# Two layers of attention on one core: the sets of ring tiles requested by GpSimd on its own DMA queue

## The chip, the cores and the metric

One core of one Trainium2 chip. The metric is the time of one execution in microseconds (us) on the device; less is better. The kernel before takes 4028.95 us, the median of 3 runs (4027.94 to 4029.24).

## The reference, cut to what matters

Two layers, each on 4 images of 32 x 32 tokens with 768 channels (12 heads of 64), everything in float32:

```python
def _L0_conv_ref(x, Wqkv, Wproj, bproj, rel_pos_h, rel_pos_w):
    ...
    q, k, v = (qkv[0], qkv[1], qkv[2])
    Rh = _get_rel_pos(H, rel_pos_h)
    Rw = _get_rel_pos(W, rel_pos_w)
    r_q = q.reshape(B * hn, H, W, hd)
    rel_h = jnp.einsum('bhwc,hkc->bhwk', r_q, Rh)
    rel_w = jnp.einsum('bhwc,wkc->bhwk', r_q, Rw)
    bias = rel_h[..., :, None] + rel_w[..., None, :]
    bias = bias.reshape(B * hn, S, S)
    scores = scale * jnp.einsum('bqc,bkc->bqk', q, k) + bias
    attn = jax.nn.softmax(scores, axis=-1)
    out = jnp.einsum('bqk,bkc->bqc', attn, v)
    ...
    return out @ Wproj + bproj
...
    x = x + _L0_conv_ref(_gn(x), ...)
    x = x + _L1_conv_ref(_gn(x), ...)
```

`_gn` is a group normalisation over 32 groups. The second layer differs in its weights and has a bias on queries, keys and values.

## The kernel before, in words

The five engines run programs of their own, written out by hand, and meet in semaphores. Each loops over the 8 pairs of layer and image (`lb`). An image goes through four stages: query and key tiles, the relative bias products and the value tiles (L529 to L531, L656), and then attention, head by head, and the projection (again L529 to L531).

Every operand is split into a high and a low part, so that a product is a sum of products of parts. Queries, keys and relative biases are split on the chip, stored to DRAM (`q_scratch`, `k_scratch`, `r_scratch`) and read back in the layouts that attention wants.

Attention takes the 12 heads in 6 pairs. A head has 8 steps, one for each block of 128 keys. In a step TensorE computes the scores of the block that lies two steps ahead (L577 and L579), one tile of row maxima for a later head (L558), and the product of probabilities and values of the step's own block (L592, L593, L598). ScalarE takes the exponential twice (L772, L775), VectorE subtracts to get the low part of the probabilities (L937) and reduces the maxima (L917).

The product at L577 reads a tile of the *ring*: 8 tiles of 128 x 1024, of which the even head of a pair has tiles 0 to 3 and the odd head tiles 4 to 7. A tile holds on its even partitions the head's queries (64 rows), and on odd ones bias rows by column (`REL_W`, 32 rows), bias rows by row (`REL_H`, 16 rows) and one row of maxima (`MAX_ROW`, which ScalarE's queue writes, L783). The four tiles of a head are a *set*. `load_set(e, p)` at L315 asks for one in five requests: the queries for all four tiles (L318, 1024 KB), and twice the column rows (L321) and the row rows (L313) of two tiles. Key blocks 0 to 3 use tiles 0 to 3 so; blocks 4 to 7 use the same tiles again, with only the 16 rows by row renewed: `next_bias_rows` (L324), which waits until the scores of two blocks are done (L326) and issues L313 for blocks 4 and 5, and later for 6 and 7. TensorE waits in `scores` for `set_loaded` ahead of blocks 0 and 2 and for `bias_loaded` ahead of 4 and 6.

All of these are requested by SyncE in one program order (`pair`, L371). So SyncE's order in a pair is: renewals for the even head and the sums of the odd head before; operands of the odd head's scores (L299 to L301); operands of maxima (L291 to L295); reciprocals of the pair before stored and loaded (L359, L368); wait for the even head's scores (L396) and the even set for the next pair; renewals for the odd head; operands of scores and of maxima for later heads; wait for the odd head's scores (L411) and the odd set. The first two sets of an image are requested at L483 and L494, after waits for the value stage (`v_dead`, L481 and L492), which uses the ring's memory before.

GpSimd (POOL) splits weights (`w_low`, L1142: 11 numbered 0 to 10 and one more per image), writes a block of ones (L1160) and takes the root for the normalisation (L1146). In the attention stage it has nothing to do until ScalarE has converted the projection's weights in the last pair (splits 9 and 10).

Of the kernel before, what the change touches and what calls it, by code (L numbers as in the profile page):

```python
# [5 lines left out]
F32 = mybir.dt.float32  # L6
# [6 lines left out]
LAYERS, B, HW, C = 2, 4, 32, 768  # L13
S = HW * HW
HEADS, HD = 12, 64
PAIRS = HEADS // 2
# [49 lines left out]
def two_layers(nc, x, wqkv, wproj, qk_bias, v_bias, proj_bias, by_row, by_col, code_max, code_score, member,  # L66
               result):
    with ExitStack() as ctx:
# [193 lines left out]
        def _(sp):  # L262
# [46 lines left out]
            def load_bias_rows(e, p, a, done):  # L309

                first = SET * e + 2 * (a % 2)
                rows = both_rows("r", p, e * HW + a * BH, BH).rearrange("r (a s) -> r a s", a=1)
                sp.dma_start(ring.bitcast(F32)[REL_H, first:first + 2, :], rows.to_broadcast([2 * BH, BB, S])).then_inc(done, 16)  # L313

            def load_set(e, p):  # L315
                dst = ring.bitcast(F32)[:, SET * e:SET * (e + 1), :]
                src = split_dram["q"][bass.ds(p, 1), e * HD:(e + 1) * HD, PART["q"][0], :].rearrange("a r s -> r a s")
                sp.dma_start(dst[CHANNELS], src.to_broadcast([HD, SET, S])).then_inc(set_loaded[e][0], 16)  # L318
                for i in range(2):
                    src = split_dram["r"][bass.ds(p, 1), (2 + e) * HW:(3 + e) * HW].rearrange("a (b r) l s -> (r l) (a b) s", b=BB)  # L320
                    sp.dma_start(dst[REL_W, 2 * i:2 * i + 2], src).then_inc(set_loaded[e][i], 16)  # L321
                    load_bias_rows(e, p, i, set_loaded[e][i])

            def next_bias_rows(e, p, n, a):  # L324

                sp.wait_ge(sc_done, STEPS * n + 2 * a - 2)  # L326
# [43 lines left out]
            def pair(lb, p, first=False, max_ahead=True, last=False):  # L370
                g = PAIRS * lb + p  # L371
                n = 2 * g

                next_bias_rows(0, p, n, 2)
                if not first:
                    odd_sums(lb, p - 1, g - 1)
                next_bias_rows(0, p, n, 3)
                if first:

                    sp.wait_ge(v_dead, CT * (lb + 1))  # L380
                    sp.sem_inc(gate, 1)
                    load_score_codes(1)
                load_score_ops(1, p)
                if not first:
                    load_sums(lb, p - 1, g - 1)
                if not last:

                    sp.wait_ge(max_done, STEPS * (n + 2))
                    sp.sem_inc(gate, 1)
                    load_max_ops(1, p + 1)  # L390
                if not first:
                    store_recips(lb, p - 1, g - 1)
                    load_recips(lb, p - 1, g - 1)
                if not last:

                    sp.wait_ge(sc_done, STEPS * (n + 1))  # L396
                    sp.sem_inc(gate, 1)
                    load_set(0, p + 1)

                next_bias_rows(1, p, n + 1, 2)  # L400
                even_sums(lb, p, g)
                next_bias_rows(1, p, n + 1, 3)
                if not last:
                    load_score_ops(0, p + 1)
                if max_ahead:

                    sp.wait_ge(max_done, STEPS * (n + 3))
                    sp.sem_inc(gate, 1)
                    load_max_ops(0, p + 2)
                if not last:  # L410
                    sp.wait_ge(sc_done, STEPS * (n + 2))  # L411
                    sp.sem_inc(gate, 1)
                    load_set(1, p + 1)
                else:

                    sp.wait_ge(pv_done, STEPS * (HEADS * lb + 6) + PROBS)
                    sp.sem_inc(gate, 1)
                    sp.wait_ge(copied, 16 * (lb + 2))
                    sp.sem_inc(gate, 1)
                    sp.dma_start(xT[:, :, :], state[bass.ds(lb + 1, 1)].rearrange("a (p m) s -> p (a m) s", p=P)).then_inc(x_loaded, 16)  # L420
                    load_chunk(lb, lb // B, QKV_CHUNKS + 2)
# [20 lines left out]
            with sp.Fori(0, LAYERS * B) as lb:  # L442
# [37 lines left out]
                load_chunk(lb, layer, 10)  # L480
                sp.wait_ge(v_dead, CT * lb + 2)  # L481
                sp.sem_inc(gate, 1)
                load_set(0, 0)  # L483

                sp.wait_ge(max_done, STEPS * (HEADS * lb + 1))
                sp.sem_inc(gate, 1)
# [4 lines left out]
                    sp.sem_inc(gate, 1)  # L491
                sp.wait_ge(v_dead, CT * lb + 4)  # L492
                sp.sem_inc(gate, 1)
                load_set(1, 0)  # L494
                pair(lb, 0, first=True)
                with sp.Fori(0, PAIRS - 3) as i:
                    pair(lb, i + 1)
# [638 lines left out]
        def _(pool):  # L1136
# [3 lines left out]
            def w_low(lb, j):  # L1140
                pool.wait_ge(wh_ready, CHUNKS * lb + j + 1)
                pool.tensor_tensor(wsplit(j % 2, 1), wraw[:, j % 2, :, :], wsplit(j % 2, 0), ALU.subtract).then_inc(ws_ready, 1)  # L1142

            def inverse_deviation(n):
                pool.wait_ge(norm_dve, 7 * n + 7)
                pool.tensor_tensor(grstd[:, :], gstat[:, 2:3], gstat[:, 3:4], ALU.pow).then_inc(norm_pool, 1)  # L1146
                pool.wait_ge(norm_pool, n + 1)
                pool.sem_inc(gate, 1)
# [3 lines left out]
            with pool.Fori(0, LAYERS * B) as lb:  # L1152
# [5 lines left out]
                pool.sem_inc(gate, 1)  # L1158
                ones = v_heads[:, :, 0:VH].bitcast(F32).rearrange("p h (t c) -> p h t c", c=HD + 1)[:, :, :, HD:HD + 1]
                pool.memset(ones.rearrange("p h t c -> p h (t c)"), 1.0).then_inc(ones_ready, 1)  # L1160
                for j in range(7, QKV_CHUNKS + 2):
                    w_low(lb, j)
                inverse_deviation(lb + 1)
                for j in range(QKV_CHUNKS + 2, CHUNKS):
# [58 lines left out]
```

## Time and profile before

| | |
|---|---|
| median of 3 runs | 4028.95 us |
| profiled execution, its own time | 4030.44 us |
| its span, first to last instruction | 4028.5 us |
| TensorE products busy | 3931.1 us (98%) |
| VectorE busy | 2765.5 us (69%) |
| ScalarE busy | 2081.7 us (52%) |
| GpSimd busy | 367.9 us (9%) |
| SyncE's and ScalarE's DMA queues, share of 16 engines' span | 62.3% and 0.3% |

The busy share is an average over an image's stages: VectorE is far busier in attention than in the other stages. The page lists the groups of instructions with the idle time before them and what ended it. The engine that is never idle for long sets the time, and what is to be looked for is the rest of its idle time: by which instruction, and waiting for whom. A DMA queue's row says when requests were issued; how long one took to land is asked for by its line.

### The profile page before, as it was taken

How to read it: one execution, taken by the hardware profiler on the slowest of the kernel's cores; microseconds unless marked ns; L12 is line 12 of the kernel's file. 1: busy time of each engine (PE TensorE's matmuls, PEld its weight loads, DVE VectorE, ACT ScalarE, POOL GpSimd, SP SyncE). 2: the span in 40 equal slices, each digit the busy share in tenths (PEclk: the TensorE clock that was granted, in tenths of full speed). 3: DMA queues.
4: the chain of work that ended last, by engine and by line, in shares of the span. 5: the costliest groups of instructions: out<-in, count | busy, mean ns of one | idle time of the engine just before them, and what ended most of it. 6: DMA issues, size and time to landing. Idle time of an engine off the chain costs nothing.

```text
span 4028.5 us, 58833 instructions
## 1 busy us (share of the span) xinstructions
PE 3931.1 (98%) x18916; PEld 3027.3 (75%) x18916; DVE 2765.5 (69%) x2861; ACT 2081.7 (52%) x2248; POOL 367.9 (9%) x119
## 2 busy tenths in 40 slices
PE   7999999999999999999999999999999999999998
PEld 6966689666886668866688667886678866788666
DVE  5388843887439874488754886548864589645985
ACT  2277622775327752277532775337752377423774
POOL 2100021001110011100111001110011100111001
PEclk9999999999999999999999999999999999999999
DMA  7666556665576655666556665566656666566665
GB/s 269 238 200 201 179 215 252 192 208 167 215 260 202 205 168 218 245 205 204 183 214 241 205 201 193 209 234 204 197 192 226 231 204 198 186 231 219 209 195 187
DMA packets 294844, 846.35 MB, mean 210 GB/s; under 512 B 67544, under 2 KB 143704, under 8 KB 272544
## 3 DMA queue, kind: packets, MB, share of 16 engines
q1 hardware_dynamic: 276144, 841.13, 62.3%
q10 hardware_dynamic: 18432, 1.60, 0.3%
q8 instruction: 174, 2.85, 0.3%
q14 instruction: 94, 0.77, 0.1%
HBM read 626.31 MB, written 235.14 MB: 214 GB/s over the span
## 4 chain that ended last, share of the span: by engine, by line
PE 78%; DMA 6%; ACT 5%; issue 5%; DVE 4%; SPq 2%; ACTq 1%; DVEq 0%; POOL 0%; POOLq 0%
PE ps L529 12%; PE ps L531 12%; PE ps L530 12%; PE ps L558 7%; PE ps L577 7%; PE ps L579 6%; PE ps L593 6%; PE ps L592 6%; PE ps L598 6%; PE ps L656 4%; ACT R L775 2%; DMA R<-r_scratch 2%; DVE R L937 2%; ACT p L772 1%; DMA recips_scratch<-rs 1%
## 5 line engine op out<-in xcount | busy, mean ns | idle before, releaser
L937 DVE TENSOR_TENSOR R<-p,R 128x1024 fp32r<-128x1024 f32 x768 | 951.5, 1240 | 221.9 <-ACT R L775 195.2
L772 ACT ACTIVATE p<-ps 128x1024 f32<-128x1024 f32 x768 | 789.9, 1028 | 520.6 <-PE ps L579 376.0
L917 DVE TENSOR_REDUCE nmax<-ps 128x1 f32<-128x1024 f32 x768 | 936.7, 1220 | 137.8 <-PE ps L558 131.8
L529 PE MATMUL ps<-R 128*128 128x512 f32 (+1 forms) x2880 | 1006.5, 349 | 14.4 <-DVE R L1017 8.7
L531 PE MATMUL ps<-R 128*128 128x512 f32 (+1 forms) x2880 | 1001.9, 348 | 0.0
L530 PE MATMUL ps<-R 128*128 128x512 f32 (+1 forms) x2880 | 1001.5, 348 | 0.0
L775 ACT ACTIVATE R<-ps 128x1024 fp32r<-128x1024 f32 x768 | 786.5, 1024 | 0.0
L1142 POOL TENSOR_TENSOR R<-wraw,R 128x1536 fp32r<-128x1536 f32 x97 | 360.9, 3720 | 3514.0 <-ACT R L763 3514.0
L529 PEld LDWEIGHTS ps<-R 128*128 128x128 f32 x2880 | 547.0, 190 | 94.0 <-DVE R L1017 9.5
L592 PE MATMUL ps<-R,V 128*65 128x512 f32 x1536 | 605.0, 394 | 10.9 <-ACT attn L763 8.6
L593 PE MATMUL ps<-R,V 128*64 128x512 f32 x1536 | 605.0, 394 | 0.0
L530 PEld LDWEIGHTS ps<-R 128*128 128x128 f32 x2880 | 547.0, 190 | 71.4
L531 PEld LDWEIGHTS ps<-R 128*128 128x128 f32 x2880 | 546.8, 190 | 68.9
L577 PE MATMUL ps<-R 128*128 128x512 f32 x1536 | 483.8, 396 | 22.7 <-DMA R<-r_scratch 14.3
L558 PE MATMUL ps<-R 128*128 128x512 f32 x1536 | 482.1, 395 | 4.1 <-DVE nmax L917 4.0
L598 PE MATMUL ps<-R,V 128*65 128x512 f32 x1536 | 480.0, 394 | 1.0
L579 PE MATMUL ps<-R 128*128 128x512 f32 x1536 | 477.5, 392 | 0.0
L577 PEld LDWEIGHTS ps<-R 128*128 128x128 f32 x1536 | 284.7, 188 | 142.3 <-ACT R L775 23.3
L579 PEld LDWEIGHTS ps<-R 128*128 128x128 f32 x1536 | 288.9, 188 | 65.9
L558 PEld LDWEIGHTS ps<-R 128*128 128x128 f32 x1536 | 278.3, 189 | 70.7 <-DVE nmax L917 18.3
L598 PEld LDWEIGHTS ps<-R,V 128*65 128x65 f32 x1536 | 207.3, 135 | 150.7 <-DVE R L937 4.9
L593 PEld LDWEIGHTS ps<-R,V 128*64 128x64 f32 x1536 | 206.8, 135 | 144.3 <-issue 1.2
(53 smaller groups left out, 2141.4 us busy)
## 6 DMA issues: line engine op xcount, KB each, us to landing
R<-q_scratch SPq DMA_DIRECT2D x96, 1024.0 KB, 6.7
R<-r_scratch SPq DMA_DIRECT2D x576, 128.0 KB, 4.9
wraw<-in_wqkv SPq DMA_DIRECT2D x75, 768.0 KB, 5.7
q_scratch<-R SPq DMA_DIRECT2D x48, 1024.0 KB, 4.7
k_scratch<-R SPq DMA_DIRECT2D x48, 1024.0 KB, 4.2
r_scratch<-R SPq DMA_DIRECT2D x48, 1024.0 KB, 5.3
R<-k_scratch SPq DMA_DIRECT2D x192, 256.0 KB, 3.9
R<-k_scratch SPq DMA_DIRECT2D x96, 512.0 KB, 4.6
```

The costliest lines, as they stand in the source:

```text
L529: pe.matmul(out, a[0], b[0], start=first, stop=False)
L530: pe.matmul(out, a[0], b[1], start=False, stop=False)
L531: return pe.matmul(out, a[1], b[0], start=False, stop=last)
L558: last = pe.matmul(dst[:, ks], Qm[e][:, j * P:(j + 1) * P], Km[e][:, ks], start=True, stop=True)
L577: pe.matmul(out, K1[e][:, ks], ring[:, SET * e + u % 4, qs], start=True, stop=False)
L579: last = pe.matmul(out, K2[e][:, ks], Q2[e][:, qs], start=False, stop=True)
L592: pe.matmul(ps[0:HD + 1, 6 + part, :], vh[:, u, :], Ph[u % PROBS][:, qs], start=(u == 0), stop=False)
L593: pe.matmul(ps[0:HD, 6 + part, :], vl[:, u, :], Ph[u % PROBS][:, qs], start=False, stop=False)
L598: last = pe.matmul(ps[0:HD + 1, 6 + half, :], vh[:, u, :], Pl[u % PROBS][:, qs], start=False, stop=(u == STEPS - 1))
L775: act.activation(Ph[u % PROBS], D(u % 2), ACT.Exp, scale=SCALE).then_inc(probs_ready, 1)
L917: dve.tensor_reduce(nmax[:, e, j:j + 1], D(1) if spare and j % 2 else D(2), AX_X, ALU.max, negate=True).then_inc(max_taken, 1)
L937: dve.tensor_tensor(Pl[u % PROBS], p32[:, u % 2, :], Ph[u % PROBS], ALU.subtract).then_inc(lo_ready, 1)
```

## The change

GpSimd asks for all sets. `load_set` moves from SyncE's program to GpSimd's, with its requests unchanged and in the same order. GpSimd asks for the first two sets of an image after the ninth weight split, behind waits for `v_dead` as before and for the stores of all split tiles, which SyncE's own order had covered; then, in a loop over five pairs and the two heads, it waits for the scores of the head that used the ring half and asks for the next set. SyncE keeps the renewals, the operands of scores and of maxima, the sums and the reciprocals; its wait for the even head's scores moves down, to stand ahead of the operands of the next pair's scores (L299).

```diff
@@ -391,27 +382,21 @@
                     load_recips(lb, p - 1, g - 1)
-                if not last:
-
-                    sp.wait_ge(sc_done, STEPS * (n + 1))
-                    sp.sem_inc(gate, 1)
-                    load_set(0, p + 1)
 
                 next_bias_rows(1, p, n + 1, 2)
                 even_sums(lb, p, g)
                 next_bias_rows(1, p, n + 1, 3)
                 if not last:
+
+                    sp.wait_ge(sc_done, STEPS * (n + 1))
+                    sp.sem_inc(gate, 1)
                     load_score_ops(0, p + 1)
                 if max_ahead:
 
                     sp.wait_ge(max_done, STEPS * (n + 3))
                     sp.sem_inc(gate, 1)
                     load_max_ops(0, p + 2)
-                if not last:
-                    sp.wait_ge(sc_done, STEPS * (n + 2))
-                    sp.sem_inc(gate, 1)
-                    load_set(1, p + 1)
-                else:
+                if last:
...
@@ -480,7 +465,6 @@
                 sp.wait_ge(v_dead, CT * lb + 2)
                 sp.sem_inc(gate, 1)
-                load_set(0, 0)
...
                 sp.wait_ge(v_dead, CT * lb + 4)
                 sp.sem_inc(gate, 1)
-                load_set(1, 0)
                 pair(lb, 0, first=True)
...
@@ -1141,6 +1124,24 @@
+            def load_set(e, p):
+                dst = ring.bitcast(F32)[:, SET * e:SET * (e + 1), :]
+                src = split_dram["q"][bass.ds(p, 1), e * HD:(e + 1) * HD, PART["q"][0], :].rearrange("a r s -> r a s")
+                pool.dma_start(dst[CHANNELS], src.to_broadcast([HD, SET, S])).then_inc(set_loaded[e][0], 16)
+                for i in range(2):
+                    src = split_dram["r"][bass.ds(p, 1), (2 + e) * HW:(3 + e) * HW].rearrange("a (b r) l s -> (r l) (a b) s", b=BB)
+                    pool.dma_start(dst[REL_W, 2 * i:2 * i + 2], src).then_inc(set_loaded[e][i], 16)
+                    load_bias_rows(e, p, i, set_loaded[e][i])
...
@@ -1158,7 +1159,26 @@
-                for j in range(7, QKV_CHUNKS + 2):
+                for j in range(7, QKV_CHUNKS):
+                    w_low(lb, j)
+
+                pool.wait_ge(v_dead, CT * lb + 2)
+                pool.sem_inc(gate, 1)
+                pool.wait_ge(stage_stored[0], 16 * NSTAGED // 2 * (lb + 1) + 16)
+                pool.sem_inc(gate, 1)
+                pool.wait_ge(stage_stored[1], 16 * NSTAGED // 2 * (lb + 1) + 16)
+                pool.sem_inc(gate, 1)
+                load_set(0, 0)
+                pool.wait_ge(v_dead, CT * lb + 4)
+                pool.sem_inc(gate, 1)
+                load_set(1, 0)
+                with pool.Fori(0, PAIRS - 1) as p:
+                    for e in range(2):
+
+                        pool.wait_ge(sc_done, STEPS * (HEADS * lb + 2 * p + e + 1))
+                        pool.sem_inc(gate, 1)
+                        load_set(e, p + 1)
+                for j in range(QKV_CHUNKS, QKV_CHUNKS + 2):
                     w_low(lb, j)
```

SyncE's program before, in the middle of a pair inside the loop over pairs, from the end of the reciprocals to the first renewal for the odd head:

```order
L396 ISA
L318 ISA [waits sc_done]
L318 DMA R<-q_scratch 64x4x1024
L321 DMA R<-r_scratch 32x2x1024
L313 REGISTER_ALU
L313 DMA R<-r_scratch 16x2x1024
L321 DMA R<-r_scratch 32x2x1024
L313 ISA
L313 DMA R<-r_scratch 16x2x1024
L326 REGISTER_ALU
L313 ISA [waits sc_done]
L313 DMA R<-r_scratch 16x2x1024
```

The last row is the renewal; the set's five requests stand ahead of it. The same place now (line numbers of the changed kernel, where L359 loads the reciprocals and L313 is the renewal):

```order
L359 DMA recip<-recips_scratch 64x1024 [waits rs_stored,an_ready]
L359 DMA recip<-recips_scratch 64x1024
L317 ISA
L313 ISA [waits sc_done]
L313 DMA R<-r_scratch 16x2x1024
```

The renewal follows the reciprocals directly. GpSimd's program at its new loop, for the even head, which before held nothing between the weight splits 8 and 9 (L1139 is the request for queries, L1142 that for rows by column, L1134 that for rows by row):

```order
L1139 ISA [waits sc_done]
L1139 DMA R<-q_scratch 64x4x1024
L1142 ISA
L1142 DMA R<-r_scratch 32x2x1024
L1134 REGISTER_ALU
L1134 DMA R<-r_scratch 16x2x1024
L1142 DMA R<-r_scratch 32x2x1024
L1134 ISA
L1134 DMA R<-r_scratch 16x2x1024
```

The same five requests stand behind a wait for scores alone.

## Rows read from the trace of the kernel before

**Rows 1.** The page, busy time by engine (us, share of the span, instructions)
```profile
PE 3931.1 (98%) x18916; PEld 3027.3 (75%) x18916; DVE 2765.5 (69%) x2861; ACT 2081.7 (52%) x2248; POOL 367.9 (9%) x119
```

**Rows 2.** Waits of TensorE: us in total, times, longest us
```profile
PE ps L577 <- DMA R<-r_scratch: 14.3, 12, 2.5
...
PE ps L577 <- ACT R L775: 5.8, 11, 0.7
```

**Rows 3.** Chain that ended last, around 864: start us, us, what
```profile
864.01 0.02 SPq L327
...
864.22 8.07 DMA R<-r_scratch
```

**Rows 4.** Timeline of TensorE: start us, us, what [idle before <-releaser]
```profile
872.41 0.72 PE L577 MATMUL ps<-R 128*128 128x512 f32 x2 [1.03 <-DMA R<-r_scratch]
```

**Rows 5.** Landing by line: L313 near 864.2 and near 869.8, then all of L318
```profile
DMA to landing us min/median/max: 8.1/8.1/8.1
DMA to landing us min/median/max: 2.9/2.9/2.9
DMA to landing us min/median/max: 5.4/6.7/7.6
```

**Rows 6.** Timeline of SyncE's queue, second image: start us, us to issue, request
```profile
746.83 0.65 SPq L318 DMA_DIRECT2D R<-q_scratch  x1
835.84 0.66 SPq L318 DMA_DIRECT2D R<-q_scratch  x1
858.45 1.15 SPq L368 DMA_DIRECT2D recip<-recips_scratch  x2
859.95 0.66 SPq L318 DMA_DIRECT2D R<-q_scratch  x1
863.12 1.67 SPq L313 DMA_DIRECT2D R<-r_scratch  x2
927.02 0.66 SPq L318 DMA_DIRECT2D R<-q_scratch  x1
```

**Rows 7.** Windows: stretch, us, busy by engine, clock, DMA share, GB/s
```profile
857.50:859.50 2.00, 2.00 (x10) 1.35 (x9) 0.98 (x1) 2.00 (x4) 0.00 (x0) 1.00 0.00 0
859.90:868.00 8.10, 7.79 (x35) 5.13 (x34) 7.59 (x7) 6.35 (x9) 0.00 (x0) 1.00 0.95 271
719.90:722.50 2.60, 2.60 (x13) 1.88 (x12) 2.58 (x4) 1.20 (x2) 0.00 (x0) 1.00 1.01 375
```

**Rows 8.** Waits of SyncE's queue: us in total, times, longest us
```profile
SPq L412 <- PE ps L579: 235.1, 40, 9.6
...
SPq L397 <- PE ps L579: 38.7, 8, 5.2
```

**Rows 9.** Landing of L783 on ScalarE's queue, 719.9 to 723, then 741 to 746
```profile
DMA to landing us min/median/max: 3.5/3.6/3.7
DMA to landing us min/median/max: 1.8/2.1/2.5
```

**Rows 10.** L1142, POOL's weight split, by duration: ns min/median/max
```profile
L1142 POOL TENSOR_TENSOR R<-wraw,R x97: 3417/3522/6517, 14.8 to 4002.6; 128x1536 fp32r<-128x1536 f32 x97
```

**Rows 11.** Timeline of SyncE's queue, the first set of the second image
```profile
691.00 0.67 SPq L318 DMA_DIRECT2D R<-q_scratch  x1
```

**Rows 12.** Timeline of TensorE, first score product of the second image
```profile
705.97 0.70 PE L577 MATMUL ps<-R 128*128 128x512 f32 x2 [0.43 <-issue]
```

**Rows 13.** Timeline of POOL, second image: weight splits 8 and 9
```profile
667.29 3.52 POOL L1142 TENSOR_TENSOR R<-wraw,R 128x1536 fp32r<-128x1536 f32 x1 [6.60 <-ACT R L763]
952.36 3.48 POOL L1142 TENSOR_TENSOR R<-wraw,R 128x1536 fp32r<-128x1536 f32 x1 [281.55 <-ACT R L763]
```

**Rows 14.** Window over one head: us, then PE, PEld, DVE, ACT, POOL busy
```profile
882.00:904.00 22.00, 22.00 (x97) 15.30 (x96) 20.02 (x21) 16.33 (x18) 0.00 (x0) 1.00 0.68 205
```

**Rows 15.** Chain that ended last, its longest pieces, beside split 9
```profile
954.14 2.79 DVE R L937
```

**Rows 16.** L937 by duration: ns min/median/max, first and last start us
```profile
L937 DVE TENSOR_TENSOR R<-p,R x768: 1209/1225/2793, 209.1 to 3960.0; 128x1024 fp32r<-128x1024 f32 x192
```

More of the change, by code:

```diff
@@ L313, in load_bias_rows @@
                 sp.dma_start(ring.bitcast(F32)[REL_H, first:first + 2, :], rows.to_broadcast([2 * BH, BB, S])).then_inc(done, 16)
[L315 to L322, printed above, removed]
             def next_bias_rows(e, p, n, a):
@@ L1142, in w_low, with both_rows, load_bias_rows @@
                 pool.tensor_tensor(wsplit(j % 2, 1), wraw[:, j % 2, :, :], wsplit(j % 2, 0), ALU.subtract).then_inc(ws_ready, 1)
+            def both_rows(what, p, first, count):
+                return split_dram[what][bass.ds(p, 1), first:first + count].rearrange("a r l s -> (a r l) s")
+            def load_bias_rows(e, p, a, done):
+                first = SET * e + 2 * (a % 2)
+                rows = both_rows("r", p, e * HW + a * BH, BH).rearrange("r (a s) -> r a s", a=1)
+                pool.dma_start(ring.bitcast(F32)[REL_H, first:first + 2, :], rows.to_broadcast([2 * BH, BB, S])).then_inc(done, 16)
+            def load_set(e, p):
[6 more added lines that the diff above has]
+                    load_bias_rows(e, p, i, set_loaded[e][i])
             def inverse_deviation(n):
```

## The prediction

> **What bounds the kernel now.** I read the page first. TensorE is busy for 98% of the span [rows 1], so moved requests can give back only what TensorE spends idle, and only where a DMA ends that idle time. TensorE's waits come next [rows 2]. One group concerns this change: the first score product of a key block (L577) waited 12 times, 14.3 us together and 2.5 us at most, for a transfer from `r_scratch`. The view has no other wait for a transfer that the change touches; L577's waits for ScalarE, 5.8 us, have other causes. So 14.3 us, 0.35% of the span, is the ceiling on a direct gain.
>
> The chain of waits around one of the 12 shows which transfer it is [rows 3]. SyncE waited for scores until 864.01 (L327), so it was not late; the renewal of bias rows (L313) that this wait released went out 0.2 us later and took 8.07 us to land; TensorE resumed at 872.41, after 1.03 us of waiting [rows 4]. The next renewal, of the same line and size, asked for at 869.8, landed in 2.9 us [rows 5]. The difference is what was ahead of it in the queue. SyncE's timeline [rows 6] has a whole set of ring tiles requested from 859.95 to about 864, itself behind the two `recip` requests at 858.45. During that stretch the DMA engines were at a share of 0.95; from 857.5 to 859.5 they moved nothing [rows 7]. The set could have run in that hole: sets follow each other at the pace of the heads, four in the 89.0 us from 746.83 to 835.84, 22.3 us each [rows 6], and 22.3 us after 835.84 is 858.1, some 2 us before 859.95. SyncE waits for scores ahead of an odd head's set 40 times (L412), but ahead of an even head's set only 8 times (L397) [rows 8]: 32 of 40 even sets are asked for late.
>
> **The change part by part.** *SyncE gives up the sets.* Twelve per image, five requests of some 0.65 us each, 0.66 us for the first [rows 6]. I put nothing on the issue time itself, since the renewal was released by TensorE's scores and not by SyncE [rows 3], and everything on what lies in the queue.
>
> *The renewals lose the set ahead of them.* At this stall the renewal had to land within 8.07 - 1.03 = 7.0 us [rows 3, 4]; at the longest, 2.5 us [rows 2], within 5.6 us, if it took as long. No request on POOL's queue is in the trace, so the landing beside one is bounded by 2.9 us, an idle queue, and 8.1 us, as now [rows 5]. The nearest row is ScalarE's queue beside a full queue of SyncE: four small requests at 720 to 722 landed in 3.5 to 3.7 us, with the DMA engines at a share of 1.01 [rows 7, 9], where such requests took 1.8 to 2.5 us at 742 to 744 [rows 9]. A second, full queue cost 1.5 us there. I take 2.9 + 1.5 = 4.4 us, inside both limits. All 12 waits go; I keep one mean wait, 14.3 / 12 = 1.2 us, as left over, because I have read the limit of one alone.
>
> *POOL's requests: are they in time?* Call the price of one x. From below: SyncE's 0.66 us for the same request [rows 6]; from above 3.52 us, the median of POOL's weight splits [rows 10]. I take 1.5 us, the geometric middle of the ends, since no row is nearer, and SyncE's landing, 6.7 us [rows 5]. Inside an image a set is released when a head's scores end and read one head later, 22.3 us. Its first three requests open the first tile: 3 x 1.5 + 6.7 = 11.2 us, or 17.3 us at 3.52. All five: 14.2 us, or 24.3 us, for a tile that is due two of eight steps later, at 22.3 + 5.6 = 27.9 us. In time at either end, so no cost; beyond it each us late would be one of TensorE's.
>
> At an image's start there is less room. The first set is asked for at 691.00, when SyncE's wait for TensorE ahead of it (L477) ends [rows 11], and its first score product starts at 705.97 [rows 12]: 15.0 us. At x = 1.5 us the tile is open after 11.2 us, and nothing is lost. The limit is x = (15.0 - 6.7) / 3 = 2.8 us. The second set, POOL's sixth to eighth request, is due six steps, 16.7 us, later, at 31.7 us: it needs 8 x 1.5 + 6.7 = 18.7 us, and its limit is x = (31.7 - 6.7) / 8 = 3.1 us.
>
> *POOL's new waits.* It now waits for dead tiles, stored split tiles and finished scores, in its own order. Behind them stand the weight splits 9 and 10. Split 9 started at 952.36, after 281.55 us of waiting for ScalarE [rows 13]; the last set of that image was asked for at 927.02 [rows 6]. Ahead of them split 8 ends at 667.29 + 3.52 = 670.8 [rows 13], long before 691. No cost.
>
> *VectorE beside POOL.* In a head's 22 us VectorE has 20.0 us of work [rows 14], so 2 us of delay per head are covered. POOL can hold it: beside split 9, which ended at 955.84 [rows 13], one low split of probabilities (L937) took 2.79 us [rows 15] against a median of 1.225 us [rows 16]. One such hold per head, 1.57 us, fits into the 2 us; several do not, and that is rival C. I cost it at nothing.
>
> The Trainium skill ("SBUF — State Buffer", section "Who interferes with whom") states that a VectorE instruction with two SBUF inputs is held by a GpSimd instruction that reads SBUF and not by one that only writes, and infers that generating descriptors needs the write side. By that rule C is out. The trace agrees as far as the weight split goes, which does read SBUF; it has no row of the other kind.
>
> **Sum.** The profiled execution took 4030.4 us, 1.5 us over the median of the runs, 4028.95. 4030.4 - 14.3 + 1.2 = 4017.3, and against the median 4015.8, so **4016 us**, 0.32% less. About 0.2%, 8 us, is what a measurement of this kernel can tell from no change.
>
> **The rivals.** *A: the renewals stay late.* Both queues run on the same DMA engines. If those serve requests by age, a renewal still waits for the set, and only the set's earlier start, 2 us of 859.95, helps, less whatever POOL is slower by. With all of it eaten: 4029. With 1.4 us eaten, 0.6 us is left at each of 12 waits, 7 us: 4022. I say 4025, chance 0.20. For it speaks the share of 0.95; against it ScalarE's 3.6 us beside full engines.
>
> The Trainium skill ("DMA: Bandwidth & Descriptors", section "Issuing engines are not separate DMA queues") states that issuing from several engines saves only the issuing time; by it A is the outcome, about 4029. ScalarE's landings do not agree with it wholly, as they did not take the 5 to 7 us of SyncE's own.
>
> *B: the first set of each image comes late.* At x = 3.52 us the first tile opens after 17.3 us against 15.0, and the second set's after 8 x 3.52 + 6.7 = 34.9 us against 31.7: 3.2 us in all in each of 8 images, 26 us, so 4042. It decides from 2.8 us per request. For it: POOL's only work on whole tiles takes that long. Against it: a request moves no tile through POOL. Chance 0.13.
>
> *C: VectorE is held through every request.* If five requests of SyncE's price, 0.64 us, keep VectorE off as the weight split did, that is 3.2 us per head, 1.2 us over the 2 us of slack: 80 sets inside images x 1.2 = 96 us, so 4112. It decides from 2 us of holding per head. For it: the 2.79 us operation. Against it: a request has no operand in SBUF for POOL to read. Chance 0.12.
>
> **How the numbers follow.** Forecast 0.55, A 0.20, B 0.13, C 0.12. The range takes in the forecast, A and B and leaves C out: from 4012, where all 14.3 us go and half of the 5.8 us that L577 waits for ScalarE [rows 2] with them (4028.95 - 14.3 - 2.9 = 4011.8), to 4042, the far end of B. The forecast's own range is 4012 to 4020. Faster by over 0.2%: 0.55, the forecast. Within 0.2%: 0.20, A. Slower by over 0.2%: 0.25, B and C.
>
> **What would show it.** Right: TensorE's wait at L577 for `r_scratch` falls from 14.3 us to under 3; renewals beside a set land in 4 to 5 us; sets begin within 0.2 us of the scores that release them; VectorE's L937 keeps its median of 1.225 us. Wrong: renewals that still land in 8 us at those places (A); a wait of 2 to 3 us ahead of the first score product of every image (B); L937 lengthened in every head (C); or a new wait of TensorE for another transfer, which I have not priced.

## The result, and the profile after

The changed kernel takes **4037.57 us**, the median of 17 runs (4026.31 to 4046.94). The kernel before, run beside it, takes 4024.26 us (17 runs, 4014.91 to 4031.58). The ratio is 1.0035 with a 95% interval of 1.0026 to 1.0044: slower by 13 us, where 13 us of gain was forecast (4028.95 - 4016).

The profiled execution of the changed kernel took 4026.31 us, the shortest of its 17; that of the kernel before took 4030.44, more than its median. So the two profiles show what each transfer does, and not all of the 13 us.

Lines have moved up by 17: L577 is now L560, L579 is L562, L558 is L541, L937 is L920, L917 is L900. On SyncE, L313 is now the renewal alone; GpSimd's requests are L1139, L1142 and L1134. The page's busy times and its row of GpSimd's queue:

```profile
PE 3927.8 (98%) x18916; PEld 3021.4 (75%) x18916; DVE 2765.2 (69%) x2861; ACT 2082.2 (52%) x2248; POOL 629.2 (16%) x599
q0 software_dynamic: 50688, 176.19, 15.3%
```

GpSimd's requests, with ns min/median/max of one:

```profile
L1139 POOL DMA_DIRECT2D R<-q_scratch x96: 636/638/797, 192.1 to 3912.8; - x96
L1142 POOL DMA_DIRECT2D R<-r_scratch x192: 529/542/562, 192.9 to 3914.5; - x192
L1134 POOL DMA_DIRECT2D R<-r_scratch x192: 503/509/537, 193.4 to 3915.1; - x192
```

A request costs GpSimd 0.5 to 0.64 us, no more than it cost SyncE [rows 6]. The landing of the queries (L1139), and then that of all renewals (L313):

```profile
DMA to landing us min/median/max: 5.2/6.8/8.4
DMA to landing us min/median/max: 2.5/3.2/9.6
```

The queries land as before, 6.8 us in the median against 6.7 [rows 5], but a renewal can still take 9.6 us. TensorE's waits, us in total, times, longest:

```profile
PE ps L560 <- DMA R<-r_scratch: 15.8, 14, 2.4
...
PE ps L560 <- ACT R L758: 5.9, 11, 0.7
```

The wait that was to go from 14.3 us to under 3 is 15.8 us, in 14 places [rows 2]. Two neighbouring renewals show it. GpSimd's timeline has the first request of each set that they follow:

```profile
1262.86 0.64 POOL L1139 DMA_DIRECT2D R<-q_scratch  x1 [19.72 <-PE ps L562]
...
1287.01 0.64 POOL L1139 DMA_DIRECT2D R<-q_scratch  x1 [21.30 <-issue]
```

SyncE's timeline has the renewals, and the line behind them the landing of the first:

```profile
1267.85 0.60 SPq L313 DMA_DIRECT2D R<-r_scratch  x1
...
1290.42 0.62 SPq L313 DMA_DIRECT2D R<-r_scratch  x1
```
```profile
DMA to landing us min/median/max: 7.1/7.1/7.1
```

And the chain around 1290 with the landing of the second, and TensorE's timeline with the wait behind it:

```profile
1290.42 9.13 DMA R<-r_scratch
```
```profile
1299.67 1.08 PE L560 MATMUL ps<-R 128*128 128x512 f32 x2 [2.15 <-DMA R<-r_scratch]
```

What is to be seen is when a renewal is in, counted from the set's first request: 1267.85 + 7.1 - 1262.86 = 12.1 us, and 1290.42 + 9.13 - 1287.01 = 12.5 us. In the kernel before, on one and the same queue, it was 864.22 + 8.07 - 859.95 = 12.3 us [rows 3, 6]. For these renewals a queue of their own has changed nothing.

The records of single packets in the trace show that the data itself comes late, and not only the signal that it has landed. The renewal asked for at 1316.53 is alone on SyncE's queue, 5.0 us behind a set: its 32 packets of 4096 bytes begin 2.1 to 5.7 us after the request, and it lands after 6.4 us. For the renewal at 948.04, with no set ahead, they begin after 1.4 to 2.0 us, and it lands after 2.7 us.

The wait at 1299.67 also costs more than its 2.15 us. TensorE's granted clock, 1.00 up to the wait, is 0.50 for 3.4 us from 1299.84 on, which is the lower of its two levels (1.2 instead of 2.4 GHz). The view of windows:

```profile
1301.00:1303.00 2.00, 2.00 (x6) 1.32 (x5) 0.50 (x1) 1.35 (x2) 0.00 (x0) 0.50 0.93 359
```

At half of the clock, 3.4 us of products lose about 1.7 us (an estimate from these two numbers). Not every wait of this length is followed by it: behind the one of 2.38 us at 1844.03 the clock stays at 1.00. In the kernel before, all three of L577's waits for `r_scratch` of over 1.7 us (at 374, 1869 and 2367) are followed by 3.4 us at 0.50; of the four in the changed kernel's profile only this one is.

Two other rivals can be read off. VectorE's low split of probabilities, beside 480 requests of GpSimd's, has the median of before [rows 16]:

```profile
L920 DVE TENSOR_TENSOR R<-p,R x768: 1210/1225/2807, 209.6 to 3957.3; 128x1024 fp32r<-128x1024 f32 x192
```

And the second image's first set is asked for at 687.88, 14.0 us ahead of its first score product, which waited 0.28 us (0.43 before [rows 12]); GpSimd's timeline, then TensorE's:

```profile
687.88 0.67 POOL L1139 DMA_DIRECT2D R<-q_scratch  x1 [20.97 <-PE ps L514]
```
```profile
701.91 0.70 PE L560 MATMUL ps<-R 128*128 128x512 f32 x2 [0.28 <-issue]
```

### The profile page after: what moved, and what is told of

Its sections match the earlier page's. It is cut to its first block, busy times and chain, and to the rows that moved or that the text cites. A ratio compares the mean times of both kernels' runs of the same rounds, so it can differ in the third digit from the quotient of the medians.

```text
span 4024.4 us, 59467 instructions
## 1 busy us (share of the span) xinstructions
PE 3927.8 (98%) x18916; PEld 3021.4 (75%) x18916; DVE 2765.2 (69%) x2861; ACT 2082.2 (52%) x2248; POOL 629.2 (16%) x599
## 3 DMA queue, kind: packets, MB, share of 16 engines
q0 software_dynamic: 50688, 176.19, 15.3%
## 4 chain that ended last, share of the span: by engine, by line
PE 80%; DMA 5%; ACT 5%; issue 5%; DVE 3%; ACTq 1%; SPq 0%; DVEq 0%; POOL 0%; POOLq 0%
PE ps L512 12%; PE ps L514 12%; PE ps L513 12%; PE ps L541 8%; PE ps L560 7%; PE ps L562 7%; PE ps L576 7%; PE ps L581 7%; PE ps L575 7%; PE ps L639 4%; DMA R<-r_scratch 3%; ACT R L758 2%; DVE R L920 1%; ACT p L755 1%; DMA recip<-recips_scratch 1%
## 5 line engine op out<-in xcount | busy, mean ns | idle before, releaser
L920 DVE TENSOR_TENSOR R<-p,R 128x1024 fp32r<-128x1024 f32 x768 | 951.5, 1240 | 221.2 <-ACT R L758 203.9
L900 DVE TENSOR_REDUCE nmax<-ps 128x1 f32<-128x1024 f32 x768 | 936.4, 1219 | 139.9 <-PE ps L541 132.9
L560 PE MATMUL ps<-R 128*128 128x512 f32 x1536 | 485.1, 397 | 24.5 <-DMA R<-r_scratch 15.8
L541 PE MATMUL ps<-R 128*128 128x512 f32 x1536 | 481.3, 394 | 3.3 <-DVE nmax L900 2.9
L562 PE MATMUL ps<-R 128*128 128x512 f32 x1536 | 476.8, 392 | 0.0
L560 PEld LDWEIGHTS ps<-R 128*128 128x128 f32 x1536 | 283.3, 188 | 147.9 <-issue 25.6
L1139 POOL DMA_DIRECT2D R<-q_scratch x96 | 61.8, 644 | 1808.4 <-PE ps L562 1499.6
L562 PEld LDWEIGHTS ps<-R 128*128 128x128 f32 x1536 | 288.6, 188 | 66.0
L541 PEld LDWEIGHTS ps<-R 128*128 128x128 f32 x1536 | 277.2, 188 | 69.9 <-DVE nmax L900 18.3
```

What stands on the lines that cost most here:

```text
L541: last = pe.matmul(dst[:, ks], Qm[e][:, j * P:(j + 1) * P], Km[e][:, ks], start=True, stop=True)
L560: pe.matmul(out, K1[e][:, ks], ring[:, SET * e + u % 4, qs], start=True, stop=False)
L562: last = pe.matmul(out, K2[e][:, ks], Q2[e][:, qs], start=False, stop=True)
L900: dve.tensor_reduce(nmax[:, e, j:j + 1], D(1) if spare and j % 2 else D(2), AX_X, ALU.max, negate=True).then_inc(max_taken, 1)
L920: dve.tensor_tensor(Pl[u % PROBS], p32[:, u % 2, :], Ph[u % PROBS], ALU.subtract).then_inc(lo_ready, 1)
```

## The experiments

### The same kernel on another chip

`a1_again` is the changed kernel, with no edit.

> The changed kernel once more, for a second profile and more times. Two theories are tested in this group. Queue theory: the renewal of an even head's fourth block, now alone in SyncE's queue, is served only when the odd set on POOL's queue has drained, so it lands later than when both stood in one queue; this costs more than the odd heads' renewals gain. Request theory: POOL's requests are irregular in themselves (some sets take longer, whoever else uses the DMA engines), and each set moved costs its share. Both expect 4037 us here, within 5 us, and TensorE's waits for r_scratch at 15 to 30 us.

Measured: 4035.32 us (12 runs, 4027.77 to 4040.1) beside 4033.35 for the kernel before (22 runs): 1.0006, interval 0.9997 to 1.0015. TensorE's wait:

```profile
PE ps L560 <- DMA R<-r_scratch: 21.0, 22, 2.7
```

So the loss is between 0 and 0.4%, by chip; on neither of the two is there a gain, and the wait is there again.

`b1_before` is the kernel before, with no edit, to learn how its wait varies.

> The kernel before once more, for its profile beside the changed kernel's of the same kind of chip. Both theories expect the ratio 1.000, TensorE's waits for r_scratch at 12 to 20 us, nearly all of them for odd heads' renewals, and even heads' renewals landing in 5.2 us.

Measured: 4019.71 us (10 runs), 1.0004 (0.9991 to 1.0017) to 4020.69 us in its own other runs (25, with which b2 to b4 are compared as well), and

```profile
PE ps L577 <- DMA R<-r_scratch: 13.4, 14, 2.0
```

### Half of the move

An even head's renewal follows the *odd* set closely, and an odd head's renewal the even set. So the two halves of the move can be tried alone. `a2_odd_on_sync` leaves even sets with GpSimd and gives odd sets back to SyncE, with its `load_set` as before:

```diff
+                if not last:
+                    sp.wait_ge(sc_done, STEPS * (n + 2))
+                    sp.sem_inc(gate, 1)
+                    load_set(1, p + 1)
...
+                load_set(1, 0)
                 pair(lb, 0, first=True)
...
                 with pool.Fori(0, PAIRS - 1) as p:
-                    for e in range(2):
+                    for e in range(1):
```

> Even sets asked for by POOL, odd sets by SyncE as before. Queue theory: even heads' renewals land in 5.2 us again, odd heads' stay as in the changed kernel, TensorE waits for r_scratch under 5 us in all, and the time is 4008 to 4018 us, under the kernel before. Request theory: half the sets moved, half the loss, 4031 us.

Measured: **4013.91 us** (6 runs, 4008.87 to 4018.74), 0.9954 (0.994 to 0.9969): faster than either kernel. L560 is L574 here:

```profile
PE ps L574 <- DMA R<-r_scratch: 1.6, 4, 0.5
```

`a3_even_on_sync` is the other half: odd sets with GpSimd, even sets with SyncE, ahead of the odd head's renewals as before.

```diff
+                if not last:
+
+                    sp.wait_ge(sc_done, STEPS * (n + 1))
+                    sp.sem_inc(gate, 1)
+                    load_set(0, p + 1)
...
-                    for e in range(2):
+                    for e in range(1, 2):
```

> Odd sets asked for by POOL, even sets by SyncE as before. Queue theory: the late even sets are back and the even heads' renewals still stand behind POOL's queue, so both waits add up, 25 to 35 us for r_scratch, and the time is 4038 to 4050 us. Request theory: 4031 us.

Measured: 4042.43 us (11 runs), 1.0027 (1.0014 to 1.0039). The wait is the longest of the four:

```profile
PE ps L575 <- DMA R<-r_scratch: 28.4, 27, 2.8
```

The view of waits does not tell even heads from odd ones. This table does; it is worked out from the landing events of the 48 renewals of each kind for key blocks 4 and 5 (landing is that of the last part, counted from the request), and from TensorE's idle time that ends at such a landing, so that its sums lie up to 1.2 us above those of the view.

| kernel | sets asked by, even / odd | even renewals: mean us, over 7 us, wait | odd renewals: the same |
|---|---|---|---|
| before | SyncE / SyncE | 5.25, 2, 0.3 us | 5.43, 10, 14.9 us |
| changed | GpSimd / GpSimd | 6.45, 21, 15.3 us | 5.53, 9, 1.7 us |
| a2 | GpSimd / SyncE | 5.38, 1, 0.2 us | 5.50, 8, 2.1 us |
| a3 | SyncE / GpSimd | 6.46, 21, 12.0 us | 5.63, 14, 17.6 us |

Each half has its own effect. Even sets with GpSimd take the odd renewals' wait from 14.9 or 17.6 us to about 2. Odd sets with GpSimd make the even renewals 1.2 us later and their wait 12 to 15 us; waits begin where a landing passes about 7 us (the shortest landing with a wait behind it is 6.6 to 7.4 us, by kernel and kind of head). In a1 the changed kernel's odd renewals waited longer, 6.5 us; the even ones waited 14.5 us. The change did both, and one undid the other.

Why the even renewals grew later, as medians over the heads: with SyncE the odd set is in 10.72 us after its first request, the renewal is asked for 5.61 us after that request and is in at 11.40. With GpSimd the set is in at 11.18, the renewal is asked for at 5.16, since GpSimd asks later after the same release, and is in at 11.97. (From the scores to the first request GpSimd takes 0.7 us, SyncE 0.2, as medians.) So the landing grows by 0.45 us of the later request, and by the rest because the set and then the renewal come in later.

### The renewals on GpSimd's queue too

`a4_renew_on_pool` has SyncE ask for no renewals: GpSimd asks for them between its sets.

```diff
                 sp.sem_inc(gate, 1)
-                load_bias_rows(e, p, a, bias_loaded[e][a - 2])
...
+                def renew(e, p):
+                    for a in (2, 3):
+                        pool.wait_ge(sc_done, STEPS * (HEADS * lb + 2 * p + e) + 2 * a - 2)
+                        pool.sem_inc(gate, 1)
+                        load_bias_rows(e, p, a, bias_loaded[e][a - 2])
```

> All sets and all renewals asked for by POOL, so a renewal again stands behind the set in one queue. Queue theory: even heads' renewals land in about 5.3 us again, waits for r_scratch under 6 us, 4008 to 4022 us. Request theory: nothing about POOL's requests is mended and there are more of them, 4037 us or more.

Measured: 4064.73 us (5 runs), 1.0083 (1.0066 to 1.0099).

```profile
PE ps L559 <- DMA R<-r_scratch: 24.7, 22, 2.7
...
PE ps L580 <- DVE R L919: 11.0, 8, 1.4
```

A miss, and only partly to be read: in the last pair of each image GpSimd's renewals stand ahead of weight split 9, which so comes later. In the second image it starts at 958.16, and beside it VectorE's low split of the attention outputs (L934) takes 4.84 us, where the median is 1.28. The split of probabilities (L919) stands behind that, which gives the second row; the changed kernel's view does not have it. For the renewals themselves a common queue was no remedy.

### GpSimd's late requests

In the timeline above, GpSimd's request at 1287.01 follows idle time that ended in "issue": nothing that the profile shows released it. It came some 1.8 us late by the odd head's scores, so the renewal went out 3.4 us after it instead of a median of 5.16, and took 9.13 us.
```diff
-    nc = bacc.Bacc("TRN2", target_bir_lowering=False, num_devices=1, dynamic_dma_scratch_size=8192)
+    nc = bacc.Bacc("TRN2", target_bir_lowering=False, num_devices=1, dynamic_dma_scratch_size=4096)
```

Measured: 4021.51 us (10 runs), 1.0005 (0.9994 to 1.0016). TensorE's and GpSimd's waits:

```profile
PE ps L560 <- DMA R<-r_scratch: 7.1, 11, 1.0
```
```profile
POOL R L1134 <- issue: 10.0, 15, 0.8
```

The wait halves instead of growing: GpSimd now stops 15 times, every six sets, for 0.67 us in the mean, and it does so at a later request of a set and not at the first one. `b4_ring_double` has 12288 instead of 8192 in the same line.

> The same with 12288 bytes. If the long waits come from the queue's memory, they come some 21 sets apart, fewer of them, and the sum of waits falls by 2 to 5 us. If not, they stay at heads 7, 14, 21, 28 and 35 and nothing changes.

Measured: 4037.09 us (10 runs), 1.0043 (1.0032 to 1.0055).

```profile
PE ps L560 <- DMA R<-r_scratch: 16.5, 15, 2.6
```

By the requests' times, the late ones are now 22 sets apart and 2.7 us late: rarer, and worse each. So the size does set the late requests, and they are the larger part of the changed kernel's wait; but with the least of them 7.1 us are left, and the time is no better than before. So they alone are not why the forecast gain is missing. The later even renewals are a part of it (3 of the 7.1 us in b3). Another part is that b3 lost only 6.3 us of this wait against b1, and that 4.4 of them came back at the same line with no releaser named (in b1, 0.3 us):

```profile
PE ps L560 <- issue: 4.7, 7, 1.1
```

These seven waits stand at the first score product of an image, and each ends 0.09 us after the last of the head's rows of maxima (ScalarE's queue) has landed. Why those rows were later in this profile is not shown; the row holds 0 to 4.6 us in the profiles of the kernel before, the changed kernel, a1 to a3 and b4.

### Sets in halves, or later

`b2_halves` asks for the first two tiles of a set as soon as their last blocks are done, two steps before the head ends, and for the other two at its end, so that less bulk lies ahead of a renewal. TensorE waits for three requests per half.

```diff
-                        pe.wait_ge(set_loaded[e][u // 2], (48 - 8 * u) * (g + 1))
+                        pe.wait_ge(set_loaded[e][u // 2], 48 * (g + 1))
...
+                        for i in range(2):
...
+                            pool.wait_ge(sc_done, STEPS * (HEADS * lb + 2 * p + e) + 6 + 2 * i)
+                            pool.sem_inc(gate, 1)
+                            load_half(e, p + 1, i)
```

> POOL asks for a set in two halves, each of six requests' worth of a set split over tiles: the first as soon as the two tiles it fills are free, two score steps before the head's end, the second at its end. A renewal then has half a set ahead of it. Queue theory: both heads' renewals land in under 5 us, waits for r_scratch under 3 us, 4008 to 4018 us where the changed kernel has 4035. Request theory: two requests of each six more than before and the same irregularity, 4037 us or more.

Measured: 4152.62 us (4 runs), 1.0326 (1.0298 to 1.0353): a miss by 3%. TensorE's waits, and the chain around 736:

```profile
PE ps L560 <- issue: 83.7, 46, 3.7
...
PE ps L560 <- DMA R<-rowf: 16.6, 8, 2.6
```
```profile
736.09 6.43 DMA R<-rowf
```

No wait for `r_scratch` is left. But ScalarE's rows of maxima, which go out at about the moment of the half set, now land late; all landings of `rowf` in the changed kernel, and then here:

```profile
DMA to landing us min/median/max: 1.7/2.4/7.0
DMA to landing us min/median/max: 1.7/5.2/8.0
```

The bulk has met another small transfer, on a third queue. The 83.7 us marked "issue" have no releaser in the view, but the landing events name one: 45 of the 46 waits (82.1 us) end 0.1 to 0.3 us after the last row of maxima of their head has landed. So these too are waits for `rowf`.

`c1_halves_late` asks for the same halves later: at the head's end, and two steps after it.

```diff
-                            pool.wait_ge(sc_done, STEPS * (HEADS * lb + 2 * p + e) + 6 + 2 * i)
+                            pool.wait_ge(sc_done, STEPS * (HEADS * lb + 2 * p + e + 1) + 2 * i)
```

(The minus line is b2's.)

> All sets stay on GpSimd, but go in halves that are asked for late: the first half of a set when the head that used it has ended, the second half two score steps later, at the moment when the renewal for key blocks 4 and 5 goes out. Theory (a renewal waits for the bulk that was asked for before it and is not in yet, whatever queue that bulk is on): half a set lands some 6 us after its first request, about the time at which the renewal is asked for, so the renewal has nothing old ahead of it and lands in 2.5 to 5 us, and TensorE's waits for r_scratch are 4 us or less (15.8 and 21.0 us in the two runs with whole sets on GpSimd). The renewal for blocks 6 and 7 goes out after the second half is in and lands in 3 us. Time: 0.995 to 0.998 of the kernel before if nothing else goes wrong. Rival (small transfers on other queues are hurt by bulk that is asked for at the same moment, as ScalarE's row of maxima was with early halves, 6.4 us): the row of maxima or the operands of scores come late and TensorE waits 5 us or more for them in all; the time is then 1.00 or above.

Measured: 4019.7 us (10 runs) beside 4022.26 for the kernel before (29 runs), 0.999 (0.9979 to 1.0002). The renewals' landing:

```profile
DMA to landing us min/median/max: 2.5/2.7/6.4
```

The renewals came as the theory said, and TensorE's view of waits has no row for `r_scratch` at all. The time did not follow: against the changed kernel's profile 15.8 us of waits went, and 14 us came in other rows. Two rows hold most of them:

```profile
PE ps L608 <- DVE gstat L986: 24.2, 9, 3.8
...
PE ps L560 <- issue: 6.2, 8, 1.2
```

The second was 1.7 us in the changed kernel. Seven of its eight waits stand at the first score product of an image, and all eight end 0.1 to 0.2 us after a head's last row of maxima has landed; this is the rival's wait, a little over the 5 us that it named. The first, at the statistics of the normalisation, was 17.0 us. Why it grew is not shown.

`c4_late_sets` turns it round. Each set is released three score steps later, so that the first renewal has nothing ahead of it, and the second (key blocks 6 and 7) is asked for soon after the set, on the other queue.

```diff
-                        pool.wait_ge(sc_done, STEPS * (HEADS * lb + 2 * p + e + 1))
+                        pool.wait_ge(sc_done, STEPS * (HEADS * lb + 2 * p + e + 1) + 3)
```

> All sets on GpSimd, each released three score steps later, 8.3 us after its head has ended. The renewal for blocks 4 and 5 is then asked for before the set, and the one for blocks 6 and 7 about 2.8 us after the set's first request instead of 5. Theory (a renewal lands only when the older set is in, although it is alone on its own queue): the first renewal lands in 2.5 to 3 us; the second lands 8 to 9 us after its request, 1 to 2 us beyond the limit of about 7 us, in most of the 80 heads inside images, so TensorE waits 80 to 180 us for r_scratch and the time is 4100 to 4200 us. Rival (queues are served in turn, so a small transfer on a queue of its own gets through bulk of any age): the second renewal lands in 3 to 5 us, no waits, and the time is 4010 to 4025 us.

Measured: 4278.81 us (2 runs), 1.0636 (1.0606 to 1.0666). GpSimd's first request of one set, then the renewals on SyncE's queue, the one before the set and the one after it:

```profile
893.77 0.64 POOL L1139 DMA_DIRECT2D R<-q_scratch  x1 [21.31 <-PE ps L562]
```
```profile
890.65 0.62 SPq L313 DMA_DIRECT2D R<-r_scratch  x1
...
896.03 0.62 SPq L313 DMA_DIRECT2D R<-r_scratch  x1
```

Their landings, and TensorE behind the second:

```profile
DMA to landing us min/median/max: 2.6/2.6/2.6
DMA to landing us min/median/max: 10.0/10.0/10.0
```
```profile
906.17 1.16 PE L560 MATMUL ps<-R 128*128 128x512 f32 x2 [3.05 <-DMA R<-r_scratch]
```

One renewal 3.1 us ahead of the set took 2.6 us; the next, 2.3 us behind its first request, took 10.0 us. This one is the slowest of 80, and an even head's: SyncE's own queue had the move of the odd head's output (L340, 256 KB) ahead of it, asked for at 894.16 and in at 903.03. An odd head's second renewal has only a store of 4 KB ahead of it there. One of them, asked for 2.3 us behind a set's first request at 869.60:

```profile
871.86 0.60 SPq L313 DMA_DIRECT2D R<-r_scratch  x1
```
```profile
DMA to landing us min/median/max: 8.8/8.8/8.8
```

The median is 8.2 us for the 40 of odd heads and 8.3 for the 40 of even ones, and none took less than 7.0. So the move is not the cause, and this is the test that the rival (3 to 5 us on a queue of its own) could not survive. The view of waits:

```profile
PE ps L541 <- DVE nmax L900: 96.8, 42, 4.0
PE ps L560 <- DMA R<-r_scratch: 94.1, 75, 3.0
```

The second row, 94.1 us, lies inside the expected 80 to 180. The time is 80 us beyond what was expected, because a second small transfer came late: the load of the sums, which stands behind 1.25 MB of operands of scores on SyncE's queue as it did in the changed kernel (median 4.7 us there, 10.7 here), and whose landing in the chain is

```profile
950.83 10.80 DMA rs<-sums_scratch
```

and for which VectorE waits, with TensorE behind it at the maxima (the first row):

```profile
DVE rs L939 <- DMA rs<-sums_scratch: 213.3, 40, 6.5
```

Against the changed kernel's profile the waits account for 78.3 us more at L560 and 93.9 us more at L541. The third part is TensorE itself, 4002.3 us busy against 3927.8 with the same products, at a mean granted clock of 0.982 instead of 0.997: 152 us of the span are at 0.50, in 34 stretches; in the changed kernel's profile it is 23.5 us in 5. All but the last stretch of each begin during a wait of TensorE or at most 1.9 us behind one.

### The best version again

`c3_odd_on_sync_again` is a2 on another chip; `c2_odd_on_sync_ring_half` is a2 with 4096 bytes for GpSimd's requests.

> Even heads' sets on GpSimd, odd heads' sets on SyncE, the same kernel as in the run that gave 0.9954, on another occasion beside its twin with 4096 bytes. Theory: odd renewals have their set ahead of them early enough, since the even sets are no longer in SyncE's way; even renewals keep the kernel before's landing, 5.4 us. Waits for r_scratch 0 to 4 us, ratio 0.994 to 0.997. Rival (chance of that chip): 0.998 to 1.001.

> Even heads' sets on GpSimd, odd heads' sets on SyncE as in the kernel before, with 4096 instead of 8192 bytes of descriptor memory. Theory: with half of the sets on GpSimd its late requests come at every 14th set that it asks for, half as many as with all sets, and an even head's set has no renewal of the odd head close behind it, so that hardly any wait is left to take away: waits for r_scratch 0 to 2 us, and the same time as with 8192 bytes, a ratio of 0.994 to 0.997 to the kernel before. Rival (the gain of the split was a matter of that one chip, where the change itself came out at 1.0006): 0.998 to 1.001.

Measured beside 4022.26 us for the kernel before (29 runs): c3 4013.94 us (12 runs), 0.998 (0.9969 to 0.9991); c2 **4011.6 us** (12 runs), 0.997 (0.996 to 0.9981). TensorE's wait in c3, and then in c2:

```profile
PE ps L574 <- DMA R<-r_scratch: 4.2, 7, 1.1
```
```profile
PE ps L574 <- DMA R<-r_scratch: 4.1, 6, 1.1
```

Both are faster than the kernel before by 8 to 11 us, about what the wait at L577 lost (13.4 and 14.3 us to about 4). c3's 0.998 is outside the expected 0.994 to 0.997 and at the near end of the rival's range, though its interval stays under 1; so a part of a2's 0.9954 seems to belong to that chip. c2's ratio is as expected, its wait is not (4.1 us, where 0 to 2 was expected). Between 4096 and 8192 bytes there is no difference to be told, the intervals overlap.

## Why the prediction was wrong

**What bounds the kernel, and the ceiling:** right in the main. Only L577's wait for `r_scratch` was to be had. Where a version took most of it (a2, c3, c2) and added nothing, it gained 8 to 19 us by chip. That 19 is more than the ceiling of 14.3 us fits what the prediction left out: a wait can be followed by products at half of the clock. In the kernel before that happened three times behind this wait, some 5 us more. No run tests this by itself.

**"32 of 40 even sets are asked for late":** right, and it is the whole gain. With the even sets on GpSimd the odd renewals' wait fell from 14.9 us to 1.7 (6.5 in a1).

**"The renewals lose the set ahead of them":** this is the step that failed. It took a queue of its own for freedom from the set, and forecast a landing of 2.9 + 1.5 = 4.4 us. The renewals for blocks 4 and 5 took 6.45 us for even heads and 5.53 us for odd ones; their landing went with that of the set ahead, on one queue or on two: for even heads 11.4 us after the set's first request before, 12.0 now, as medians. The 1.5 us came from ScalarE's requests beside full engines [rows 9]: a real row, but of requests whose distance from the bulk ahead of them I had not read. The same line took 6.43 us in b2, close behind a half set.

The Trainium skill ("DMA: Bandwidth & Descriptors", section "Issuing engines are not separate DMA queues") says that issuing from several engines saves the issuing alone; the trace agrees, 12.1 to 12.5 us on two queues against 12.3 on one. The same page's section "Queues, rings and completion order" says that each DMA engine takes turns between the rows of queues, a packet at a time, and that such a packet is typically 9 to 17 descriptors. By that a renewal alone on its queue waits on each engine for the packet under way, and not for the whole set. The runs do not tell how much of a set that is, so they neither bear the rule out nor refute it; what they show is a median of 8.2 us in c4, 2.6 us with no set ahead. Nor do they settle whether age decides, or something near it. Of the changed kernel's 88 renewals for blocks 4 and 5 that went out with a set under way, 74 landed after the set's last part and 14 up to 0.9 us before it; in c4 the even heads' second renewals, asked for at about the time of the set's fifth request, landed 2 to 5.5 us before the set was whole.

**The odd sets** were never priced as a loss. Rows 8 already said that SyncE waits 40 times of 40 ahead of an odd set, so that these sets were in time and had nothing to win by the move. What they could lose was there too: a set that is asked for or lands later makes the renewal behind it later, by about its whole amount. I tested GpSimd's lateness against the sets' own due times, with 22.3 - 11.2 = 11 us to spare, and not against that of the renewal, which had 7.0 - 5.25 = 1.8 us.

**GpSimd's price:** 1.5 us was taken, 0.5 to 0.64 us measured, just under the lower end. The sign that sets begin within 0.2 us of the scores failed: it is 0.7 us. That a few requests would come 1.8 us late was in no term, and it makes 10.0 us of the wait.

**The rivals.** A had the mechanism, and the share of 0.95 [rows 7] was the sign for it; but it ended at 4025, no change, since it saw only the even sets' earlier start and not the odd sets' later one. B is out at a price of 0.64 us, and C at an unchanged 1.225 us; both held the "slower" side, so the outcome came from a case that had no place there. 4037.57 lies inside the range, on the side of B but not by B.

**What stays open.** Between profiles the wait for `r_scratch` differs by 15.8 or 21.0 us less 13.4 or 14.3, which is 1.5 to 7.6 us. That covers the 2 us of the second chip, and not the 13 us of the first, where the profiled execution was the shortest of 17. A part of what the longer ones lost is in their mean granted clock: 0.997 in the shortest, 4026.31 us, and 0.994 in the longest, 4046.94 us. With TensorE busy for 98% of the span, 0.003 of 4030 us is about 12 of these 20.6 us (an estimate). In every profile the stretches at 0.50, but for the one at the end of the span, begin during a wait of TensorE or at most 1.9 us behind one, but the longer executions have no trace, so which waits theirs followed stays open.

## What to carry to other kernels

In these runs a small transfer that is due soon waits for the bulk asked for just before it, whichever queue either is on; what helps is distance in time, so count from the bulk's first request to the small transfer's landing. Before moving a group of requests, split it by who was late: move the ones whose issuing engine was behind, leave those that it was waiting to send. And price a move against what stands behind the moved transfer, not only against that transfer's own due time.

## What the runs showed of the hardware that was not expected

- Asking is as cheap on GpSimd as on SyncE, 0.5 to 0.64 us, and VectorE's median beside it is unchanged.
- Bulk on one queue delays small transfers on two others alike: SyncE's renewals from 2.6 us to a median of 8.2 (c4), ScalarE's rows of maxima from a median of 2.4 us to 5.2 (b2).
- A wait of TensorE of some 2 us can cost it about as much again: behind that of 2.15 us at 1299.67 the granted clock is 0.50 for 3.4 us, behind that of 2.38 us at 1844.03 it stays at 1.00.
